# The last node pass of a graph network: its first product with 128 contracted rows and half-zero weights, in place of two 64-row products

## What was changed

The two 64-row products of a pair, which contract partitions 0 to 63 and 64 to 127 and lie on the two halves of the array, become two products that each contract all 128 partitions; the weights of the other node set are zeros. Waits, PSUM tiles, signals and the order of the products are the same.

```diff
                         for q in range(2):
-                            at = slice(q * D, (q + 1) * D)
-                            pe.matmul(p_f[f][q][:, :], W.conv1[at, f * P:(f + 1) * P],
-                                      ht[e % 2][at, v, :, :].rearrange("p a b -> p (a b)"), start=True, stop=True
+                            pe.matmul(p_f[f][q][:, :], W.conv1_pair[:, q, f * P:(f + 1) * P],
+                                      ht[e % 2][:, v, :, :].rearrange("p a b -> p (a b)"), start=True, stop=True
                                       ).then_inc(f_ready[f], 1)
```

## What the kernel has to compute

```python
h = jnp.maximum(_layernorm(x, axis=-1), 0.0)
...
def _gat_conv(x, src, dst, W, a_s, a_d, b, heads, out_ch, concat):
    n = x.shape[0]
    h = (x @ W).reshape(n, heads, out_ch)
    al_s = jnp.einsum('nhc,hc->nh', h, a_s)
    al_d = jnp.einsum('nhc,hc->nh', h, a_d)
    ...
h = _gat_conv(x, src, dst, W1, a1_src, a1_dst, b1, HEADS, HID_CH, True)
h = jax.nn.elu(h)
return _gat_conv(h, src, dst, W2, a2_src, a2_dst, b2, 1, OUT_CH, False)
```

## Baseline

| | |
|---|---|
| time, median of 3 runs | 11714.21 us (11702.63 to 11715.26) |
| the profiled execution: its time, its span | 11707.38 us, 11705.6 us |
| TensorE matmul, busy share of the span | 63% |
| VectorE, ScalarE, GpSimd, busy share | 64%, 27%, 59% |
| mean granted TensorE clock | 0.714 of full speed |
| first products (line 2331), first and last start | 8011.4 us, 9045.5 us |

### One profiled run, no edit

How to read it: one execution, slowest core, us unless ns; L and a number is a source line. 1 busy time by engine, 2 the same in 40 slices (tenths; PEclk the granted TensorE clock), 3 DMA queues, 4 the chain that set the end, 5 groups by cost and what they waited for, 6 DMA issues and landing times. The chain is left out here.

```text
span 11705.6 us, 129137 instructions
## 1 busy us (share of the span) xinstructions
PE 7377.2 (63%) x34406; PEld 5501.1 (47%) x34406; DVE 7451.7 (64%) x18794; ACT 3198.8 (27%) x5974; POOL 6877.4 (59%) x6374
## 2 busy tenths in 40 slices
PE   3556666664555575333465555557888888887776
PEld 2445555553444454222353222225666666665665
DVE  6978888886666685222694333335676777776665
ACT  0122222222333342000121000004776333332111
POOL 0067777775777403777206777772111777776777
PEclk8677777776666797555566666666777999996555
DMA  5333432222222384111342222222333223222222
GB/s 196 112 117 120 124 112 73 75 71 61 63 63 63 121 303 168 31 33 34 120 173 60 33 33 34 33 33 88 133 133 130 65 68 71 69 71 66 73 75 67
DMA packets 740797, 1043.53 MB, mean 89 GB/s; under 512 B 296013, under 2 KB 435324, under 8 KB 732885
## 3 DMA queue, kind: packets, MB, share of 16 engines
q1 hardware_dynamic: 431188, 598.10, 16.6%
q0 software_dynamic: 251408, 208.17, 8.9%
q10 hardware_dynamic: 57600, 230.22, 4.9%
HBM read 625.43 MB, written 436.10 MB: 91 GB/s over the span
## 5 line engine op out<-in xcount | busy, mean ns | idle before, releaser
L1512 PE MATMUL s2d_p_row<-s2d_at,s2d_hot_turned 128*128 128x208 f16 x3136 | 553.6, 366 | 772.0 <-DVE s2d_found L1676 771.4
L1407 POOL DMA_INDIRECT s2d_ends<-h,index_a x784 | 805.9, 1028 | 238.8 <-issue 238.8
L1884 POOL DMA_INDIRECT m_got<-ends,index_a x784 | 751.2, 958 | 238.8 <-issue 218.4
L1512 PEld LDWEIGHTS s2d_p_row<-s2d_at,s2d_hot_turned 128*128 128x128 f16 x3136 | 420.5, 140 | 879.6 <-issue 446.2
L1315 POOL DMA_INDIRECT gcn_got<-scaled,index_a x392 | 376.9, 961 | 678.1 <-POOLq L64 558.9
L1873 POOL DMA_INDIRECT base<-m_rows,m_target x392 | 656.9, 1676 | 124.2 <-issue 118.9
L1994 DVE TENSOR_TENSOR m_m<-m_p_m,m_got 128x64 f32<-128x64 f32 x98 | 22.0, 225 | 1035.1 <-DMA m_got<-ends,index_a 1035.1
L2301 POOL TENSOR_TENSOR v_hx<-v_x,weights_bias 128x1024 f32<-128x1024 f32 x50 | 119.7, 2395 | 931.1 <-DMA out_nodes<-v_ob 921.7
L1941 PE MATMUL m_p_o<-weights_sum_w,m_tot 16*128 16x64 f32 x784 | 187.1, 415 | 649.0 <-ACT m_tot L1968 649.0
L1933 PE MATMUL m_p_tot<-m_same,m_factors 128*16 128x512 f32 x784 | 563.3, 886 | 11.2 <-DVE m_factors L2026 10.3
L697 POOL DMA_INDIRECT d2s_ends<-msgs,index_b x392 | 456.8, 1165 | 164.5 <-issue 117.3
(11 more groups left out here) (515 smaller groups left out, 23593.2 us busy)
## 6 DMA issues: line engine op xcount, KB each, us to landing
hx<-v_hx ACTq DMA_DIRECT2D x50, 1152.0 KB
s2d_fl<-flags_a SPq DMA_DIRECT2D x98, 512.0 KB
d2s_fl<-flags_b SPq DMA_DIRECT2D x98, 512.0 KB
tx<-v_tx ACTq DMA_DIRECT2D x50, 528.0 KB, 2.7
agg_a<-zeros POOLq DMA_DIRECT2D x25, 1040.0 KB, 41.2
agg_b<-fill_b SPq DMA_DIRECT2D x25, 1040.0 KB
o_ga<-agg_a SPq DMA_DIRECT2D x50, 520.0 KB, 7.3
o_gb<-agg_b SPq DMA_DIRECT2D x50, 520.0 KB, 8.4
```

The costliest lines, as they stand in the source:

```text
L1407: pool.indirect_dma_start(ends[g % NG][:, k, j, :], None, table, slots_of(index, j, g, k)).then_inc(gathered[g % NG][k], 16)
L1512: ins = pe.matmul(p_row[:, i, 0:S.HI], hot_turned[u][:, j, k * P:(k + 1) * P], at[u][:, w, j, :], start=(w == 0 and j == 0), stop=(w == 1 ...
L1884: pool.indirect_dma_start(got[g % NG][:, k, j, :], None, ends, slots_of(index, 1 - j, g, k)).then_inc(gathered[g % NG], 16)
```

## Timing with the edit

The kernel needs nearly the same time, 0.35% less.

| | median us | runs | lowest to highest |
|---|---|---|---|
| before | 11702.38 | 6 | 11687.75 to 11715.26 |
| after | 11662.19 | 6 | 11653.25 to 11674.25 |

The ratio is 0.9965 with a 95% interval of 0.9952 to 0.9978: the kernel became 40.2 us faster. The profiled execution of after took 11674.25 us, the slowest of its six.

The account below looks back on a forecast made before the run. The prediction took the TensorE-ScalarE loop to bound the last node pass's fifty turns of 20.55 us. Savings of 1.4 and about 1 us, capped at 2.0 a turn (99 us), give about 85: 11,630 us, range 11,590 to 11,770.

Parts of the forecast that it names:

- The two 64-row products run side by side: Last node pass, TensorE: 128-row halves no longer overlap, a product costing about 7.2 us at half clock or 3.7 at full.
- The forecast of 7.2 us at the half clock: Predicted time of one 128-row product on TensorE at the half clock, against 3.79 us for the side-by-side records before.
- The loop of TensorE and ScalarE sets the turn: Last node pass: this loop sets the 20.55 us turn; the first quarter's result, which releases ScalarE, comes no later.
- The added streaming fills the gaps: TensorE, last node pass: filled gaps keep the clock mostly up; logits lose 1.4 us, ScalarE's start about 1 us.
- the right sign: The whole kernel was forecast to become faster, with chance 0.60.
- With the clock up, a turn gains up to 2.0 us: Last node pass: the copy waiting for GpSimd caps the gain at 2.0 us a turn, 99 us; about 85 expected.
- the term: The forecast gain over the last node pass's fifty turns, about 85 us with some turns missing the cap.
- The rival: Last node pass: clock falls ahead of logits, TensorE needs some 21.7 us a turn, kernel near 11,770 us; slower 0.26.

## Afterwards

### Why the prediction was right, and half of its size missing

The main cause of the measured 40 us: with the first product in 128-row form TensorE spends about twice the time on products of 512 columns, and the granted clock in the middle of the pass goes from 0.78 to 0.88. In that stretch, 800 us long, ScalarE waits 55.3 us for first products in place of 98.2, although each takes longer at a given clock. That the clock and not the 128-row form does it is shown by a kernel that kept the 64-row pairs and made the pair of the second output half three times, two of them for nobody: as long on TensorE, clock 0.93, 0.9942 (0.9926 to 0.9959) of the time before. How much of the 40 us lies in the pass is known from one pair of profiled executions alone, in which the pass took 22.5 us less.

The prediction's steps, one by one:

- *The two 64-row products run side by side, so the 128-row form doubles the product.* Right: 1.99 us became 3.65 us at the full clock. The forecast of 7.2 us at the half clock came out at 5.2 to 5.4 us in two turns read from the trace, in which the clock was at the low level for only part of the product. The Trainium skill, "TensorEngine Tiling (Array Packing)", Key Properties, says that tiles can work in parallel; the trace agrees. It also says there that changing the tiling mode drains TensorE; in the trace of before no pause is seen at the change (logits from 8534.23 us for 3.24 us, the 64-row products from 8537.40 us).
- *The loop of TensorE and ScalarE sets the turn, and its first quarter (one output half for one node set, the unit that ScalarE takes) comes no later.* Right: ScalarE's first exponential started 2.11 us after the product's start before; with the change it was 2.09 us in a turn with the low clock and no more than 1.41 us in one where the clock fell late. Not in the sum: the second quarter's product now follows the first's, and ScalarE's second exponential starts on the mean 0.36 us later behind its first. Over fifty turns that is an estimated 18 us.
- *The added streaming fills the gaps behind which the clock falls, so it stays up mostly.* This is the step that failed, in its reason and in its size. With the change the clock fell from 1.00 to 0.50 around the logits in a turn in which TensorE's records were back to back, and the next logits, behind 1.04 us of idle time, ran at the full clock; and with seven 32-column products added per half chunk to the 64-row kernel TensorE had a record for 792.62 of 800 us, at a clock of 0.71 and with 194.5 us more. A fall needs no idle gap, and records in the gaps don't prevent it. In size: the logits, about 2 us at the full clock, still took over 2.7 us in 19 of the 39 turns in the middle of the pass, against 27 before. So the clock rose for a reason other than the one given, and to that extent the right sign was luck. What the kernels with a high clock did is spend more time on products of 512 columns: 0.88 with the change, 0.93 with the repeated pairs, 0.97 with the change and one more such product ahead of the logits. Which property of these products the gate goes by, the runs don't settle. The Trainium skill, "TensorE: Matmul & The Clock Gate", Part 1, says that the gate goes by how busy TensorE has recently been. By the records' busy time the trace does not agree, since the kernel with the most of it had the lowest clock. The two levels of the page, 1.2 and 2.4 GHz, are the 0.50 and 1.00 of the rows.
- *With the clock up, a turn gains up to 2.0 us, where ScalarE's copy that waits for GpSimd caps it; 85 us in all.* Right as a mechanism: with one more 512-column product ahead of the logits the clock was 0.97, the mean turn 19.1 us against 20.8, ScalarE began its first exponential right behind that copy in 34 of 42 turns, and the kernel took 86.0 us less than before (0.9930). The change alone holds the clock up for only part of the time (0.88; right behind the copy in 13 of 39 turns) and pays for the later second quarter, and so it got 40 us: half of the term.
- *The rival: the clock falls as today and the longer product makes the pass slower, 11,770 us.* It did not happen with the change. Its price shows in the parts. With 128 rows in the first half chunk alone the product took 6.08 us in a slow turn, the clock was 0.84 and the kernel at 0.9995 of before: ScalarE's waits for first products shrank by 1.04 us a turn, and 0.89 us went again at the second quarter, ahead of the copy that waits for GpSimd and around the output's stores. With 128 rows in the second half chunk alone 1.78 us ahead of the logits stayed idle, the logits took 3.5 us, and the kernel was at 0.9991. The halves don't add up: the gain came with both together.

Open: why the repeated 64-row pairs (0.9942) seem to do better than the change (0.9965). Their intervals touch. With the repeated pairs the quarters of the first output half arrive together, without the 0.36 us that the second one costs here, and the clock was 0.93 against 0.88, but no run takes these apart.

### What to carry to other kernels

A clock of between 0.5 and 1.0 in a stage whose loop goes through TensorE can be time to be had, and worth more than TensorE's own work: here the change, which doubles the first product's time, and one useless product of 512 columns per turn on top of it took 86 us off together. Don't read the records' busy share as a sign of a full clock; read the granted clock of short stretches and look at which products stand ahead of each fall. Try such a change whole, since here each half of it alone gave nothing that could be measured (0.9995 and 0.9991 of the time before, with intervals that take in 1).

### What the runs showed of the hardware

With the change the clock fell to half with matmul records back to back (8.00 of 8.00 us, the granted clock 1.00, then 0.86, then 0.50). It was lowest (0.71) in the kernel with seven added 32-column products per half chunk, whose TensorE showed a record for 99% of the time (792.62 of 800 us). In that kernel the second product took 7.09 us at the low level and 3.69 us at the full one.

Its products of 32 columns take about as long as their weight loads: 14 records in 1.75 us, 0.125 us each, beside 1.64 us of weight loads at the full clock, and 3.19 us beside 3.06 at the low level. So the clock counts there too, though little is streamed.
